# Router counts in two parts, the residual's base rows on another engine, and x asked for earlier, in a one-core attention and routing layer

## The chip, the core and the metric

The kernel runs on one core of a Trainium2 chip. A core has TensorE (matrix products, written PE in the profile, its weight loads PEld), VectorE (DVE), ScalarE (ACT), GpSimd (POOL) and SyncE (SP), which here only issues DMAs. Each engine runs its own queue of instructions in order, and semaphores tie the queues together. On-chip memory is SBUF; products are summed in PSUM, of which three banks (`ps_m`) are shared by the projections. The metric is the device time of one execution in microseconds (us), lower is better.

## The reference

The input x is 8 batches of 512 rows of 256. Cut to what matters:

```
x = x + attention(layernorm(x))        # 16 heads of 16; sigmoid scores, divided by their sum
n = layernorm(x)
scores = n @ w_router                  # one number per row
top = the 384 rows of a batch with the highest scores
out = n, with the rows in top replaced by gelu(n @ w_block)
x = x + out
```

So the last sum is, for each row, `x1 + n` where the row is not among the 384 and `x1 + gelu(...)` where it is. The kernel calls the first part the base: `base = n * passed + x1`, where `passed` is 1 for rows that keep n and 0 for the others, and `routed` is the opposite. Whether a row is among the 384 is found by counting, for each row, how many rows have a higher score.

## The kernel before

A batch is worked on in several steps at once. Step b computes the scores, sigmoids and weighted sums of batch b, and beside them the projections of batch b + 1 and the second half (output projection, second normalisation, router, block product, gelu, output) of batch b - 1. Steps 1 to 6 carry all of this; the profile calls nothing a step, but one takes about 44 us. Steps 2 to 5 are the body of a loop (`run_steps`), the others are written out. Step 7 is laid out in its own way (`last_step`).

There is no scheduler. Each engine's queue is written by hand, in `step` functions, one per engine. TensorE's jobs stand in a table (`QUAD_JOBS`): a step has eight quads of four score units, and jobs such as `("h", 1, -1)`, the block product's second half for batch b - 1, are attached to a quad. Each job names a PSUM bank and waits until the bank's last user has been read (`taken[...]`). The block product's second half waits for `taken["xt"]`, which VectorE's `lo_rows(b, 1)` (line 1228) signals; the next step's first projection, in the same bank, waits for `taken["h"]`, which VectorE's second `gelu` (line 1399) signals.

Products are computed in split form: a high part (a cast on ScalarE) and a low part, the difference (VectorE, or GpSimd for the attention rows). The normalised rows `xn2` of a batch are turned for the block product by way of memory: SyncE stores them (line 454), loads them back as blocks (`rows_from_memory`, line 465, four DMAs for each half), VectorE transposes the blocks (`turn_rows`, line 1220), ScalarE takes the high part (line 935), VectorE the low part (`lo_rows`, line 1228). The next batch's rows take the same way at a step's start: store (line 429), load of four DMAs (line 437), transposition (line 1205).

The router's counts are `count_higher` (lines 1371 to 1375), three instructions for each of four groups of 128 rows (two for the first). `choose` (lines 1384 to 1387) makes `routed` and `passed` from them. GpSimd's `residual_base` (lines 1767 and 1771) makes the base rows with four instructions of 512 columns; in step 7 VectorE does it (`last_base`, line 1409). `residual` (line 1361) adds the attention's result into `x1`, which SyncE had filled with x from memory (line 557), after the base rows of the batch before were made (`base_done`).

Of the kernel before, what the change touches and what calls it, by code (L numbers as in the profile page):

```python
# [22 lines left out]
ALU = mybir.AluOpType  # L23
# [3 lines left out]
P = 128  # L27
B, S, H = 8, 512, 256
HEADS = 16
D = H // HEADS  # L30
TC = S // P
# [67 lines left out]
def is_last(b):  # L99
    return isinstance(b, int) and b == LAST  # L100
# [44 lines left out]
def nth(b, per, i=0):  # L145

    return b * per + i + 1


def layer(nc, x, wq_t, wk_t, wv_t, wo_t, w_router, w_block, out):  # L150
# [3 lines left out]
    x_d = x.rearrange("b (s p) h -> b p s h", p=P)  # L154
    out_d = out.rearrange("b (s p) h -> b p s h", p=P)

    with ExitStack() as ctx:
# [3 lines left out]
        def sem(name):  # L161
            return ctx.enter_context(nc.semaphore(name))
# [35 lines left out]
        x1 = sb("x1", [P, TC, H])  # L198
# [77 lines left out]
        left_done = sem("left_done")  # L276
# [92 lines left out]
        def _(sp):  # L369
# [98 lines left out]
            def values(b, on):  # L468
# [22 lines left out]
                if on[0] and not (isinstance(b, int) and b == 0):  # L491
                    value["based"] = nth(b - 1, 2, 1)
# [16 lines left out]
            def step(b, on):  # L509
                value = values(b, on)  # L510
                first_batch = isinstance(b, int) and b == -1
                if "written" in value:
                    blocks_to_memory(value)
                if "written" in value and on[0] and not (isinstance(b, int) and b == 0):
                    blocks_from_memory(value)
# [38 lines left out]
                if on[0] and not is_last(b):  # L554
                    if "based" in value:
                        sp.wait_ge(base_done, value["based"])
                    sp.dma_start(x1[:, :, :], x_d[b]).then_inc(x1_in, 16)
# [566 lines left out]
        def _(dve):  # L1124
# [280 lines left out]
            def last_base(b, i):  # L1405

                dve.wait_ge(rank_done, nth(b, 4, 3))
                for t in (2 * i, 2 * i + 1):
                    op = nc.vector.scalar_tensor_tensor(base[:, t, :], xn2[:, t, :], passed[:, t:t + 1], x1[:, t, :],
                                                        ALU.mult, ALU.add)  # L1410
                op.then_inc(base_done, 1)
# [128 lines left out]
            def last_step():  # L1540
# [20 lines left out]
                last_base(b - 1, 0)  # L1561
# [4 lines left out]
                last_base(b - 1, 1)  # L1566
# [45 lines left out]
            def step(b, on):  # L1612
# [57 lines left out]
                if on[-1]:  # L1670
                    count_higher(b - 1, range(TC))
                    choose(b - 1)
                    lo_rows(b - 1, 0)
                    turn_rows(b - 1, 1)
                if isinstance(b, int) and b == LAST - 1:
                    split_rest(b + 1, 2)
# [6 lines left out]
                if on[-1]:  # L1683
                    lo_rows(b - 1, 1)
                if on[-1]:
                    normalise(b, 2)
                if isinstance(b, int) and b == LAST - 1:
                    split_rest(b + 1, 3)
                if on[-1]:
                    gelu_arg(b - 1, 0)  # L1690
                    gelu_arg(b - 1, 1)
                if first:
                    norm_1(1)
# [32 lines left out]
        def _(pool):  # L1726
# [35 lines left out]

            def residual_base(b, i):

                pool.wait_ge(rank_done, nth(b, 4, 3))
                chunks = slice(2 * i, 2 * i + 2)
                nc.gpsimd.tensor_tensor(base[:, chunks, :], xn2[:, chunks, :],  # L1767
                                        passed[:, chunks].unsqueeze(2).broadcast_to([P, 2, H]), ALU.mult
                                        ).then_inc(left_done, 1)
                pool.wait_ge(left_done, nth(b, 2, i))  # L1770
                nc.gpsimd.tensor_tensor(base[:, chunks, :], base[:, chunks, :], x1[:, chunks, :], ALU.add  # L1771
                                        ).then_inc(base_done, 1)
# [60 lines left out]
            def step(b, on):  # L1833
# [16 lines left out]
                if on[-1]:  # L1850
                    residual_base(b - 1, 0)
                    residual_base(b - 1, 1)
# [36 lines left out]
```

## Time and profile before

| | |
|---|---|
| time, median of 3 runs | 383.57 us (383.15 to 383.98) |
| the profiled execution | 383.11 us |
| its span | 381.3 us |
| granted TensorE clock, mean | 0.997 of full speed |
| PE busy | 358.1 us, 94% |
| DVE busy | 309.4 us, 81% |
| ACT busy | 314.3 us, 82% |
| POOL busy | 96.1 us, 25% |
| DMA queue q1 | 67.78 MB, 69.1% of 16 engines' span |

The span runs from the first instruction to the last; the rest of the execution's time lies around it. A busy share is a mean over the whole span. It does not say which engine is waited for at a given point; the waits and the timeline do. In a timeline row the bracket at the end gives how long the engine stood idle before the instruction and what ended that wait.

### The profile page before, as it was taken

How to read it: one execution, taken by the hardware profiler on the slowest of the kernel's cores; microseconds unless marked ns; L12 is line 12 of the kernel's file. 1: busy time of each engine (PE TensorE's matmuls, PEld its weight loads, DVE VectorE, ACT ScalarE, POOL GpSimd, SP SyncE). 2: the span in 40 equal slices, each digit the busy share in tenths (PEclk: the TensorE clock that was granted, in tenths of full speed). 3: DMA queues.
4: the chain of work that ended last, by engine and by line, in shares of the span. 5: the costliest groups of instructions: out<-in, count | busy, mean ns of one | idle time of the engine just before them, and what ended most of it. 6: DMA issues, size and time to landing. Idle time of an engine off the chain costs nothing.

```text
span 381.3 us, 8030 instructions
## 1 busy us (share of the span) xinstructions
PE 358.1 (94%) x2632; PEld 200.1 (52%) x2632; DVE 309.4 (81%) x938; ACT 314.3 (82%) x393; POOL 96.1 (25%) x93
## 2 busy tenths in 40 slices
PE   7999999998999998999989998999989999999982
PEld 7754444545454545444535463545455446567672
DVE  5964355789978999789988899789997896679897
ACT  4578888888879977889878989799779898988871
POOL 4010012005321073202530063210632034120233
PEclk9999999999999999999999999999999999999998
DMA  7479385859975995779948697769957679790011
GB/s 221 150 196 194 128 172 140 221 148 273 162 234 154 235 236 138 248 162 277 192 127 242 174 264 158 234 131 272 211 130 238 154 204 205 208 196 2 2 58 55
DMA packets 61082, 68.11 MB, mean 179 GB/s; under 512 B 29376, under 2 KB 46144, under 8 KB 61056
## 3 DMA queue, kind: packets, MB, share of 16 engines
q1 hardware_dynamic: 61056, 67.78, 69.1%
q8 instruction: 14, 0.23, 0.3%
q14 instruction: 12, 0.10, 0.1%
HBM read 39.98 MB, written 27.26 MB: 176 GB/s over the span
## 4 chain that ended last, share of the span: by engine, by line
issue 35%; PE 28%; DVE 18%; POOL 12%; DMA 3%; ACT 2%; SPq 1%; DVEq 0%; POOLq 0%
PE ps_m L587 8%; PE ps_o L730 7%; PE ps_s L707 4%; PE ps_o L779 4%; POOL base L1767 3%; PE ps_s L757 3%; POOL att_t L1760 3%; POOL base L1771 3%; DVE stats L1127 2%; POOL rstd L1755 2%; DVE xn L1193 2%; POOL rstd L1750 2%; ACT pr L962 1%; DVE h_out L1399 1%; DMA xn_blocks<-xn 1%
## 5 line engine op out<-in xcount | busy, mean ns | idle before, releaser
L962 ACT ACTIVATE pr<-ps_s 128x1024 f32<-128x1024 f32 x256 | 248.6, 1027 | 24.7 <-PE ps_s L707 19.5
L730 PE MATMUL ps_o<-pr,v_x 128*32 128x512 f32 x896 | 107.9, 598 | 0.3 <-DVE v_in L1347 0.2
L707 PE MATMUL ps_s<-qk_st 48*128 48x512 f32 x448 | 85.4, 453 | 1.3 <-ACT pr L962 0.6
L707 PEld LDWEIGHTS ps_s<-qk_st 48*128 48x128 f32 x448 | 36.5, 184 | 65.7 <-ACT pr L962 51.9
L730 PEld LDWEIGHTS ps_o<-pr,v_x 128*32 128x32 f32 x896 | 23.3, 109 | 50.1 <-issue 49.0
L1760 POOL TENSOR_TENSOR att_t<-att,att_t 128x512 fp32r<-128x512 f32 x13 | 16.7, 1288 | 108.7 <-ACT att_t L955 108.7
L1277 DVE TENSOR_TENSOR split<-ps_m,split 128x512 fp32r<-128x512 f32 x32 | 21.8, 680 | 11.9 <-ACT split L948 11.9
L587 PE MATMUL ps_m<-xn_t,wq 128*128 128x512 f32 x90 | 24.9, 412 | 5.6 <-DVE h_out L1399 5.6
L1755 POOL TENSOR_TENSOR rstd<-ve,minus_half 128x2 f32<-128x2 f32 x14 | 9.8, 702 | 79.8 <-DVE ve L1250 79.8
L587 PE MATMUL ps_m<-wv,xn_t 128*128 128x256 f32 x192 | 26.8, 289 | 0.0
L1319 DVE STREAM_TRANSPOSE o_x<-ps_o 128x512 f32<-128x512 f32 x28 | 19.9, 711 | 8.4 <-PE ps_o L730 7.8
L587 PEld LDWEIGHTS ps_m<-wv,xn_t 128*128 128x128 f32 x192 | 23.7, 188 | 5.3 <-issue 5.2
L948 ACT CAST split<-ps_m 128x512 fp32r<-128x512 f32 x32 | 18.9, 592 | 7.6 <-PE ps_m L587 6.8
L587 PE MATMUL ps_m<-xn_t,wk 128*128 128x512 f32 x90 | 24.3, 405 | 0.0
L1784 POOL TENSOR_TENSOR y_out<-base,h_out 128x512 f32<-128x512 f32 x14 | 18.0, 1289 | 25.0 <-DVE h_out L1399 20.2
L587 PE MATMUL ps_m<-wb,xn_t 128*128 128x256 f32 x144 | 19.9, 288 | 4.3 <-DVE xn_t L1228 4.3
L587 PE MATMUL ps_m<-wo,att_t 128*128 128x256 f32 x168 | 23.7, 290 | 0.1
L587 PEld LDWEIGHTS ps_m<-wo,att_t 128*128 128x128 f32 x168 | 20.9, 188 | 4.1 <-issue 3.9
L587 PEld LDWEIGHTS ps_m<-xn_t,wq 128*128 128x128 f32 x90 | 15.7, 188 | 13.7 <-DVE h_out L1399 7.7
L587 PEld LDWEIGHTS ps_m<-wb,xn_t 128*128 128x128 f32 x144 | 17.9, 188 | 7.1 <-issue 7.1
L587 PEld LDWEIGHTS ps_m<-xn_t,wk 128*128 128x128 f32 x90 | 16.1, 188 | 4.7 <-issue 1.0
L1325 DVE TENSOR_TENSOR att_x<-o_x,rden 128x256 f32<-128x256 f32 x28 | 17.1, 611 | 1.0
(153 smaller groups left out, 516.4 us busy)
## 6 DMA issues: line engine op xcount, KB each, us to landing
qk_st<-qk_parts SPq DMA_DIRECT2D x62, 256.0 KB, 4.4
qk_parts<-split SPq DMA_DIRECT2D x28, 512.0 KB, 4.6
qk_st<-qk_parts SPq DMA_DIRECT2D x62, 128.0 KB, 5.2
out<-y_out SPq DMA_DIRECT2D x15, 256.0 KB, 3.1
x_in<-in_L_attn_x SPq DMA_DIRECT2D x7, 512.0 KB, 5.4
x<-in_L_attn_x SPq DMA_DIRECT2D x7, 512.0 KB, 6.4
xn_blocks<-xn SPq DMA_DIRECT2D x6, 512.0 KB, 2.6
xn_b<-xn_blocks SPq DMA_DIRECT2D x24, 128.0 KB, 3.4
```

Of the source, the lines that this page charges most:

```text
L587: mm = nc.tensor.matmul(ps_out, left(l, c), right(r, c), start=c == 0 and n == 0, stop=c == HC - 1 and n == len(PASSES) - 1)
L707: mm = nc.tensor.matmul(ps_s[:, n % 2, tile * S:(tile + 1) * S], k_st[rows, pair, kc * P:(kc + 1) * P], q_st[rows, pair, :], start=True, s ...
L730: mm = nc.tensor.matmul(ps_o[j * VW:(j + 1) * VW, :], v_x[:, kc, GROUP * g + j, :], pr[:, p, kk, j, :], start=kc == 0, stop=kc == TC - 1)
L779: mm = nc.tensor.matmul(ps_o[j * VW:(j + 1) * VW, 0:Q], v_x[:, kc, GROUP * g + j, :], weights[:, j % 2, j // 2, :], start=kc == 0, stop=kc ...
L948: nc.scalar.copy(split_part(i, 0), ps_m[bank_of("qk", i, b)][:, :]).then_inc(part1, 1)
L962: nc.scalar.activation(pr[:, r % 2, kk, 2 * pair:2 * pair + 2, :].rearrange("p j q -> p (j q)"), ps_s[:, n % 2, :], ACT.Sigmoid, scale=SCA ...
L1277: nc.vector.tensor_tensor(split_part(i, 1), ps_m[bank_of("qk", i, b)][:, :], split_part(i, 0).bitcast(F32), ALU.subtract).then_inc(taken[" ...
L1319: nc.vector.transpose(o_x[:, :, :].rearrange("p c w -> p (c w)"), ps_o[:, :]).then_inc(o_turned, 1)
L1325: nc.vector.tensor_tensor(att_x[:, :, g % 2, :], o_x[:, :, 0:D], rden[:, g, :].unsqueeze(2).broadcast_to([P, BLOCKS, D]), ALU.mult).then_i ...
L1755: nc.gpsimd.tensor_tensor(rstd2[:, own], ve2[:, own], minus_half[:, own], ALU.pow).then_inc(rstd2_done, 1)
L1760: nc.gpsimd.tensor_tensor(att_t[:, 1, i, :], att[:, i, :], att_t[:, 0, i, :].bitcast(F32), ALU.subtract).then_inc(att_lo, 1)
L1784: nc.gpsimd.tensor_tensor(y_out[:, chunks, :], base[:, chunks, :], h_out[:, chunks, :], ALU.add).then_inc(out_ready, 1)
```

## The change

Three things are changed. In a step's work for batch b - 1, VectorE counts for the first two groups of rows, then makes the first half's low parts and transposes the second half's blocks, then counts for the other two groups; `choose` stands behind the second half's low parts. The base rows are made on VectorE, two instructions of 256 columns before and two behind the gelu's arguments, and no longer on GpSimd. SyncE asks for x for batch b - 1 at the head of step b, between the store and the load of the next batch's rows, and no longer at the end of step b - 1.

```diff
@@ SyncE
-                if on[0] and not (isinstance(b, int) and b == 0):
-                    value["based"] = nth(b - 1, 2, 1)
+                if on[-2]:
+                    value["based"] = nth(b - 2, 2, 1)
...
                 if "written" in value:
                     blocks_to_memory(value)
+                if on[-1] and not (isinstance(b, int) and b == B):
+
+                    if "based" in value:
+                        sp.wait_ge(base_done, value["based"])
+                    sp.dma_start(x1[:, :, :], x_d[b - 1]).then_inc(x1_in, 16)
                 if "written" in value and on[0] and not (isinstance(b, int) and b == 0):
                     blocks_from_memory(value)
...
-                if on[0] and not is_last(b):
-                    if "based" in value:
-                        sp.wait_ge(base_done, value["based"])
-                    sp.dma_start(x1[:, :, :], x_d[b]).then_inc(x1_in, 16)
@@ VectorE
                 if on[-1]:
-                    count_higher(b - 1, range(TC))
-                    choose(b - 1)
+
+                    count_higher(b - 1, (0, 1))
                     lo_rows(b - 1, 0)
                     turn_rows(b - 1, 1)
+                    count_higher(b - 1, (2, 3))
                 if isinstance(b, int) and b == LAST - 1:
                     split_rest(b + 1, 2)
...
                 if on[-1]:
+
                     lo_rows(b - 1, 1)
-                if on[-1]:
+                    choose(b - 1)
                     normalise(b, 2)
+                    base_rows(b - 1, 0)
                 if isinstance(b, int) and b == LAST - 1:
                     split_rest(b + 1, 3)
                 if on[-1]:
                     gelu_arg(b - 1, 0)
                     gelu_arg(b - 1, 1)
+                    base_rows(b - 1, 1)
@@ GpSimd
-                if on[-1]:
-                    residual_base(b - 1, 0)
-                    residual_base(b - 1, 1)
```

`base_rows` is `last_base` under a new name, with the body of before: `nc.vector.scalar_tensor_tensor(base[:, t, :], xn2[:, t, :], passed[:, t:t + 1], x1[:, t, :], ALU.mult, ALU.add)` for two values of t.

VectorE's queue in the loop's body, at the counts, as the difference of the two. `higher` and `count` are the counts' results, `s_row` the scores as a row, `xn_b` and `xn_c` the blocks before and behind the transposition.

```order
 L1375 SCALAR_TENSOR_TENSOR higher,count<-s_row,score,before 128x128
+L1228 TENSOR_TENSOR xn_t<-xn_c,xn_t 128x2x256
+L1217 REGISTER_ALU
+L1220 STREAM_TRANSPOSE xn_c<-xn_b 128x512
 L1371 TENSOR_SCALAR higher,count<-s_row,score 128x256
 L1373 TENSOR_SCALAR higher,count<-s_row,score 128x256
```

The first low parts and the second transposition now stand between the second and the third group of counts.

The same queue a little later, between the third normalisation and the statistics of the next batch but one; `gate_in` holds the gelu's arguments.

```order
 L1325 TENSOR_TENSOR att_x<-o_x,rden 128x16x16
+L1409 SCALAR_TENSOR_TENSOR base<-xn,passed,x 128x256 x2
 L1391 SCALAR_TENSOR_TENSOR gate_in<-gate_in,ps_m 128x512 x2
+L1409 SCALAR_TENSOR_TENSOR base<-xn,passed,x 128x256 x2
 L1175 ISA
 L1127 BN_STATS stats<-x_in 128x6 x4
```

Four instructions of 256 columns are new there, in two pairs.

SyncE's queue from the end of one turn of the loop to the head of the next, before. `x` is `x1`, `xn_blocks` the next batch's rows in memory.

```order
L557 DMA x<-in_L_attn_x 128x4x256
L362 UNCONDITIONAL_BRANCH
L362 ISA
L500 ISA x4
L500 REGISTER_ALU
L429 DMA xn_blocks<-xn 128x1024
L437 DMA xn_b<-xn_blocks 32x16x64 x4
```

And now (the lines up to there have moved by one):

```order
L361 UNCONDITIONAL_BRANCH
L361 ISA
L499 ISA x4
L499 REGISTER_ALU
L428 DMA xn_blocks<-xn 128x1024
L517 ISA
L517 DMA x<-in_L_attn_x 128x4x256
L436 DMA xn_b<-xn_blocks 32x16x64 x4
```

The load of x has gone from ahead of the store to between the store and the blocks' load.

## Rows read from the trace of the kernel before

**Rows 1.** Waits of the whole kernel: who, for whom, total us, times, longest.
```profile
PE ps_m L587 <- DVE h_out L1399: 5.6, 5, 1.1
PE ps_m L587 <- DVE xn_t L1228: 4.3, 5, 1.0
```

**Rows 2.** Timeline, PE, the end of step 3: start us, us, instruction, idle.
```profile
194.03 1.67 PE L587 MATMUL ps_m<-xn_t,wq 128*128 128x512 f32 x6 [1.10 <-DVE h_out L1399]
```

**Rows 3.** Timeline, DVE, step 3 from the split to the third normalisation.
```profile
173.58 0.69 DVE L1277 TENSOR_TENSOR split<-ps_m,split 128x512 fp32r<-128x512 f32 x1 [0.34 <-ACT split L948]
174.19 0.74 DVE L1373 TENSOR_SCALAR_CACHE_REDUCE higher<-s_row,score 128x512 bf16<-128x512 f32 x1
...
176.19 0.47 DVE L1371 TENSOR_SCALAR_CACHE_REDUCE higher<-s_row,score 128x256 bf16<-128x256 f32 x1
...
178.66 0.97 DVE L1386 TENSOR_SCALAR routed<-rank 128x4 f32<-128x4 f32 x1
...
179.61 0.68 DVE L1228 TENSOR_TENSOR xn_t<-xn_c,xn_t 128x512 fp32r<-128x512 f32 x1
...
181.60 1.51 DVE L1228 TENSOR_TENSOR xn_t<-xn_c,xn_t 128x512 fp32r<-128x512 f32 x1
...
184.36 1.29 DVE L1325 TENSOR_TENSOR att_x<-o_x,rden 128x256 f32<-128x256 f32 x1
```

**Rows 4.** Timeline, POOL, the same stretch.
```profile
178.32 1.29 POOL L1760 TENSOR_TENSOR att_t<-att,att_t 128x512 fp32r<-128x512 f32 x1 [11.11 <-ACT att_t L955]
...
181.27 1.29 POOL L1771 TENSOR_TENSOR base<-base,x 128x512 f32<-128x512 f32 x1
```

**Rows 5.** Last load of step 3's second half of rows: timeline, SP; DMA issues, us to landing.
```profile
173.86 0.45 SPq L465 DMA_DIRECT2D xn_b<-xn_blocks  x1
...
xn_b<-xn_blocks SPq DMA_DIRECT2D x1, 64.0 KB, 4.2
```

**Rows 6.** Timeline, DVE, elsewhere: the same kinds of instruction, and step 7's base rows.
```profile
91.02 0.17 DVE L1386 TENSOR_SCALAR routed<-rank 128x4 f32<-128x4 f32 x1
...
171.48 0.42 DVE L1325 TENSOR_TENSOR att_x<-o_x,rden 128x256 f32<-128x256 f32 x1
...
356.02 0.88 DVE L1409 SCALAR_TENSOR_TENSOR base<-xn,passed,x 128x256 f32<-128x256 f32 x2
356.82 0.44 DVE L1432 STREAM_TRANSPOSE o_x<-ps_o 128x256 f32<-128x256 f32 x1
```

**Rows 7.** Steps 1 and 2: counts' begin (DVE), last load (SP), us to landing.
```profile
85.52 0.73 DVE L1373 TENSOR_SCALAR_CACHE_REDUCE higher<-s_row,score 128x512 bf16<-128x512 f32 x1
...
129.95 0.73 DVE L1373 TENSOR_SCALAR_CACHE_REDUCE higher<-s_row,score 128x512 bf16<-128x512 f32 x1
...
86.93 0.45 SPq L465 DMA_DIRECT2D xn_b<-xn_blocks  x1
...
130.44 0.45 SPq L465 DMA_DIRECT2D xn_b<-xn_blocks  x1
...
xn_b<-xn_blocks SPq DMA_DIRECT2D x1, 64.0 KB, 3.8
```

**Rows 8.** Step 6: transposition and values (DVE), product (PE), last load (SP), landing.
```profile
312.78 0.70 DVE L1220 STREAM_TRANSPOSE xn_c<-xn_b 128x512 f32<-128x512 f32 x1
...
314.31 0.40 DVE L1347 COPY v_in<-ps_m 128x256 f32<-128x256 f32 x1
...
314.77 1.66 PE L587 MATMUL ps_m<-xn_t,wk 128*128 128x512 f32 x6
...
307.65 0.54 SPq L465 DMA_DIRECT2D xn_b<-xn_blocks  x1
...
xn_b<-xn_blocks SPq DMA_DIRECT2D x1, 64.0 KB, 4.6
```

**Rows 9.** Windows at a step's head: busy of PE, PEld, DVE, ACT, POOL; PEclk, DMA share, GB/s.
```profile
194.00:195.00 1.00, 0.97 (x4) 0.83 (x5) 0.96 (x2) 0.69 (x1) 0.85 (x1) 1.00 0.73 295
195.00:196.00 1.00, 1.00 (x5) 0.78 (x5) 0.93 (x3) 0.19 (x1) 0.44 (x1) 1.00 0.00 0
```

More of the change, by code:

```diff
@@ L275, in layer @@
         rank_done = sem("rank_done")
-        left_done = sem("left_done")
         base_done = sem("base_done")
@@ L1403, in gelu, with base_rows @@
                 op.then_inc(taken["h"], 1)
-            def last_base(b, i):
+            def base_rows(b, i):
                 dve.wait_ge(rank_done, nth(b, 4, 3))
@@ L1560, in last_step @@
                 choose(b - 1)
-                last_base(b - 1, 0)
+                base_rows(b - 1, 0)
                 half_normalise(5)
@@ L1565, in last_step @@
                 half_stats_2(0)
-                last_base(b - 1, 1)
+                base_rows(b - 1, 1)
                 half_normalise(6)
@@ L1684, in step @@
                     lo_rows(b - 1, 1)
-                if on[-1]:
+                    choose(b - 1)
                     normalise(b, 2)
+                    base_rows(b - 1, 0)
                 if isinstance(b, int) and b == LAST - 1:
@@ L1691, in step @@
                     gelu_arg(b - 1, 1)
+                    base_rows(b - 1, 1)
                 if first:
@@ L1761, in lo_attention @@
                                         ALU.subtract).then_inc(att_lo, 1)
[L1763 to L1772, printed above, removed]
             def output(b, i):
```

## The prediction

> **What bounds the kernel now.** I read the waits first. TensorE waits for VectorE at two places in each of five steps: for a product's second half of low parts (line 1228), 4.3 us in five waits, and for the gelu's release of a PSUM bank (line 1399), 5.6 us in five waits [rows 1]. Its row at 194.03 us shows the second: the first product of the next step had waited 1.10 us for `h_out` [rows 2]. TensorE is otherwise without a gap, so a step is TensorE's work plus these two stalls, about 1.9 us.
>
> Then I followed VectorE back from that release in the same step (the third, called step 3; steps 1 to 6 each carry the work of one earlier batch's router). The last place where it idled is 0.34 us before the split at 173.58, waiting for ScalarE, which had waited for TensorE's product [rows 3]. From there to the gelu at 194 it has nothing but its own queue, but for a short wait for GpSimd's root in front of the normalisation. So the loop that sets a step is: TensorE to the split, VectorE's queue to the second gelu, TensorE again. Whatever lengthens VectorE's queue between 174.19 and 194 lengthens the step by as much; what shortens it shortens the step until both stalls are gone. The reader is to see that VectorE's 81% busy share hides this: here it is the bound.
>
> What in that queue is not work? Three rows are much longer than their like. `routed` at 178.66 takes 0.97 us against 0.17 elsewhere; the second low parts at 181.60 take 1.51 against 0.68 for the same instruction at 179.61; `att_x` at 184.36 takes 1.29 against 0.42 [rows 3, 6]. Each ends when a GpSimd instruction ends: the one at 178.32 lasts to 179.61, the one at 181.27 to 182.56 [rows 4]; the third stands beside the last of the four base instructions. So GpSimd's four base instructions cost VectorE 0.83 + 0.87 = 1.70 us, and GpSimd's low attention part costs 0.80 at `routed`.
>
> **The change part by part.**
>
> GpSimd's base instructions go: minus 0.83 and minus 0.87, as above. Nobody waited for their result where it would hurt, so the 1.3 to 1.5 us that each takes on GpSimd are worth nothing else.
>
> `choose` moves behind the second low parts. Then GpSimd's low attention part, which ends at 179.61 [rows 4], no longer meets it: minus 0.80. It could meet a count instead; I take that at zero, since VectorE will be waiting or transposing then (below), with 0.8 as the other end.
>
> VectorE's base rows come: four instructions in a step. The last step already runs the same line on the same buffers: 0.88 us for two, and the next instruction starts 0.80 after them [rows 6]. Two pairs are plus 1.60 us. Both pairs stand in the queue before the second gelu, so nothing covers them. The Trainium skill ("Vector Engine (DVE) Microarchitecture Reference", section "Points that are easy to get wrong") says that such an instruction with two SBUF sources that are not bf16 runs at half its throughput. That rule speaks against the change; the row does not bear it out, since 0.88 us for two is what a pair costs here with both sources in SBUF. By the rule the pairs would cost another 1.60 us a step; the sum goes by the row.
>
> The counts are cut in two, and between them come the first low parts and the transposition of the second half of rows (`turn_rows(1)`). The first low parts find their input: they are due 2.00 us after the counts begin, at 176.19 [rows 3], and take 0.60, so VectorE stands at the transposition at 176.79. But that instruction reads what four DMAs bring. SyncE issues the last of them at 173.86, and it lands 4.2 us later, at 178.06 [rows 5]. In the kernel before the transposition comes at about 180.2, so this never showed. Now VectorE waits 178.06 - 176.79 = 1.27 us, in front of two counts, the values, the second low parts, `choose`, the head group and both base pairs, all of which could have run. This wait is bounded by zero below (landing in time) and by some 2.9 above (the sixth step, below).
>
> Step 3 in sum: 1.60 + 1.27 - 0.80 - 0.83 - 0.87 = plus 0.37 us. TensorE's first stall (0.8) goes, as the second low parts now end at about 182.2, but TensorE only arrives sooner at the second, which grows by that and by 0.37. What ends last stays the second gelu.
>
> The other steps differ in when the last DMA lands against the counts. Steps 4 and 5 repeat step 3 within 0.15 us: three steps at 0.37 are 1.1. Step 1: counts from 85.52, transposition due at 88.12, landing at 86.93 + 3.8 = 90.73, a wait of 2.61, so plus 1.71. Step 2: due at 129.95 + 2.60 = 132.55, landing at 130.44 + 4.2 = 134.64 (the landing time is that of step 3), wait 2.09, plus 1.19 [rows 5, 7]. Step 6 is bound otherwise: its second gelu is not waited for, but TensorE takes up the product at 314.77 as soon as the values (`v_in`, ended 314.71) are out of the bank. The transposition began at 312.78 and the values ended 1.93 later; now it begins when the rows land, 307.65 + 4.6 = 312.25 [rows 8], and the second pair of counts comes between, 2.15 us (it begins at 176.19 in step 3 and ends 0.3 ahead of `routed`) [rows 3]: 316.33, plus 1.62, straight onto TensorE.
>
> The first x for the residual is asked for at a step's head, behind the store of the normalised rows and ahead of the load of their blocks, on SyncE's queue. It issues in 0.4 us while SyncE waits for that store anyway. The 512 KB it moves come when the DMA engines have a hole: the window 195 to 196 shows share 0.00 between the store and the block load [rows 9]. VectorE waits for that block load, and has some 0.5 us of later idle time before the counts (the 0.34 of [rows 3] and a little ahead of a normalisation), so a delay up to 0.5 is free. At the 295 GB/s of the window before [rows 9] 512 KB take 1.8 us, so the load may finish up to 0.8 after the blocks would start. I take zero, with 0 and plus 0.5 a step as ends. The x itself is asked for well ahead of its reader, a fifth of a step later; I take it as landed. The Trainium skill ("DMA: Bandwidth & Descriptors", section "Queues, rings and completion order") states that each DMA engine takes descriptors in ring order. By that rule the blocks stand wholly behind x, and the cost is what of x is left over when they are issued. No row here shows two such loads back to back.
>
> Moving x away from the step's end gives nothing: SyncE waited there for the base rows and then for the next normalisation.
>
> **Sum.** 1.71 + 1.19 + 1.11 + 1.62 = 5.6 us. The profiled execution took 383.1 us (span 381.3 and 1.8 around it), so 388.7 us. The median of the runs shown is 383.6, half a us above it; I stay with the sum.
>
> **Rivals.**
>
> (a) The forecast: VectorE waits for the rows, 388.7, own range 386 to 392. For it: in steps 1 to 3 the rows land 5.2, 4.7 and 3.9 us after the counts begin, where VectorE arrives after 2.6, and nothing in the change touches the loads that precede them.
>
> (b) Faster: the rows land before VectorE gets there, by 176.8 in step 3. Then each of steps 1 to 5 gets 1.60 - 2.50 = minus 0.90, and step 6 nothing: 378.6. A step breaks even where the rows land 0.9 us after VectorE's arrival (1.60 + wait - 2.50 = 0). For it: with x away from a step's end the queue is less loaded, and the second stack load might go sooner. Against: x, issued at the end of a step, has long landed when these rows are loaded, late in the next. A landing about 1 us earlier than I have it gives 381 to 385.
>
> (c) Slower still: x pushes the blocks back by more than VectorE's idle time. From a delay of 0.5 us each further us costs a us in each of five steps; at 1.1 that is plus 3, 391.7. Against: the hole [rows 9].
>
> (d) The half-rate rule: 1.60 a step in five steps, 396.7. Against it stands the row of the very instruction.
>
> (e) The change does not do what it says: GpSimd's remaining instructions hit VectorE at other rows, so that only half of the 2.50 comes back. That is plus 1.25 in each of five steps, 394.9. Against: what is left is one low part, three roots and two outputs a step, at their old places.
>
> **How the numbers follow.** (a) 0.62, (b) 0.15 in full and 0.11 in part, (c) 0.08, (d) 0.01, (e) 0.03. The range from 381 to 392.5 takes in (a), most of the partial (b) and (c), and leaves out the full (b), (d) and (e). A difference of 0.2% (0.8 us) is about what a measurement can tell from none. Faster by that: full (b) and half of the partial, 0.22. Within it: 0.06. Slower: 0.72.
>
> **What would show it.** Right: in steps 1 to 5 the transposition at line 1220 shows idle time released by the DMA of `xn_b`, 1.1 to 2.6 us, in front of the second pair of counts. `routed`, the second low parts and `att_x` at their short durations (0.17, 0.68, 0.42). TensorE's wait for the low parts gone and its wait for `h_out` grown to over 2 us. The four base instructions at 0.44 each. Step 6's product waiting for `v_in`. Wrong: no idle before that transposition (then (b)); line 1205 waiting a us longer a step for its blocks (then (c)); TensorE's wait for `h_out` below 1.1 us.

## The result and the profile after

| | before | after |
|---|---|---|
| time, median | 383.70 us (383.15 to 383.98, 4 runs) | 391.48 us (390.62 to 393.76, 4 runs) |
| ratio after to before, 95% interval | | 1.021 (1.017 to 1.026) |
| the profiled execution | 383.11 us, span 381.3 | 390.62 us, span 388.8 |
| granted TensorE clock, mean | 0.997 | 0.992 (the other three executions 0.978 to 0.981) |

The change makes the kernel slower by 7.5 us between the two profiled executions and by 7.8 between the medians. The forecast was plus 5.6: the direction and the mechanism hold, and the size is about a quarter too small. First the page of the kernel after: its span, the busy shares, and the head of part 4, the chain that ended last.

```profile
span 388.8 us, 8026 instructions
...
PE 359.3 (92%) x2632; PEld 201.1 (52%) x2632; DVE 303.7 (78%) x962; ACT 314.6 (81%) x393; POOL 63.4 (16%) x69
...
PE 42%; DVE 20%; issue 13%; DMA 13%; SPq 6%; ACT 2%; POOL 2%; DVEq 0%; POOLq 0%; ACTq 0%
```

VectorE has taken over GpSimd's base rows and is yet busy for 5.7 us less than before (309.4): the stretches in which it stood inside an instruction while GpSimd ran had counted as busy. GpSimd falls from 96.1 to 63.4 us. All that got shorter, and the span grew. The last line says where to look: DMAs hold 13% of the chain, where they held 3% before.

The waits of the kernel after: who, for whom, total us, times, longest.

```profile
DVE xn_c L1205 <- DMA xn_b<-xn_blocks: 11.5, 6, 3.2
DVE xn_c L1220 <- DMA xn_b<-xn_blocks: 11.3, 6, 2.6
PE ps_m L587 <- DVE h_out L1399: 10.8, 5, 2.2
...
PE ps_m L587 <- DVE xn_t L1228: 3.3, 4, 1.6
PE ps_s L707 <- DMA qk_st<-qk_parts: 1.2, 2, 0.9
...
PE ps_m L587 <- DVE v_in L1347: 1.1, 1, 1.1
```

The second line is new: 11.3 us in six waits for the second half of rows. The wait for `h_out` has grown from 5.6 to 10.8 us, and that for the low parts fell only from 4.3 to 3.3 [rows 1]. The last two lines have grown from next to nothing: TensorE waits for a stack load in step 2 (0.85 us) and in step 6 (0.33), where before it had one such wait of 0.28, and for `v_in` in step 6.

Timeline of VectorE in the kernel after, step 4, the same work as in [rows 3]: start us, us, instruction, idle before it.

```profile
222.62 0.69 DVE L1277 TENSOR_TENSOR split<-ps_m,split 128x512 fp32r<-128x512 f32 x1 [0.33 <-ACT split L948]
223.23 0.74 DVE L1373 TENSOR_SCALAR_CACHE_REDUCE higher<-s_row,score 128x512 bf16<-128x512 f32 x1
...
225.23 0.69 DVE L1228 TENSOR_TENSOR xn_t<-xn_c,xn_t 128x512 fp32r<-128x512 f32 x1
...
227.62 0.71 DVE L1220 STREAM_TRANSPOSE xn_c<-xn_b 128x512 f32<-128x512 f32 x1 [1.70 <-DMA xn_b<-xn_blocks]
...
231.03 0.69 DVE L1228 TENSOR_TENSOR xn_t<-xn_c,xn_t 128x512 fp32r<-128x512 f32 x1
...
231.83 0.17 DVE L1386 TENSOR_SCALAR routed<-rank 128x4 f32<-128x4 f32 x1
...
233.34 0.42 DVE L1325 TENSOR_TENSOR att_x<-o_x,rden 128x256 f32<-128x256 f32 x1
233.68 0.87 DVE L1409 SCALAR_TENSOR_TENSOR base<-xn,passed,x 128x256 f32<-128x256 f32 x2
...
235.67 0.87 DVE L1409 SCALAR_TENSOR_TENSOR base<-xn,passed,x 128x256 f32<-128x256 f32 x2
```

Read it against [rows 3]. The first low parts begin 2.00 us after the counts and end near 225.9; the transposition begins at 227.62 after 1.70 us of idle time that ends with the DMA. The three rows that GpSimd had lengthened are short: 0.69 for 1.51, 0.17 for 0.97, 0.42 for 1.29. The base pairs cost 0.87 each. So every piece of the sum can be seen in one stretch, and the piece in brackets is paid ahead of all that follows.

Timeline of TensorE in the kernel after, at a stack's scores in step 2, at the ends of steps 2, 3 and 4 and at the low parts of step 4:

```profile
125.62 0.74 PE L707 MATMUL ps_s<-qk_st 48*128 48x512 f32 x4 [0.85 <-DMA qk_st<-qk_parts]
...
153.32 2.68 PE L587 MATMUL ps_m<-xn_t,wq 128*128 128x512 f32 x6 [2.18 <-DVE h_out L1399]
155.79 2.13 PE L587 MATMUL ps_m<-xn_t,wk 128*128 128x512 f32 x6
...
198.84 1.66 PE L587 MATMUL ps_m<-xn_t,wq 128*128 128x512 f32 x6 [2.20 <-DVE h_out L1399]
...
231.87 1.67 PE L587 MATMUL ps_m<-wb,xn_t 128*128 128x256 f32 x12 [0.38 <-DVE xn_t L1228]
...
243.70 1.67 PE L587 MATMUL ps_m<-xn_t,wq 128*128 128x512 f32 x6 [2.18 <-DVE h_out L1399]
```

The start of this product marks a step's end: 198.84 here, 194.03 in [rows 2]. From five such starts and the product of step 6 the six steps grew by 1.40, 2.12, 1.29, 0.64, 0.58 and 1.44 us, 7.5 in all, which is the whole difference. The second row shows what the forecast had not thought of: the six products that take 1.66 us at 198.84 take 2.68 at 153.32, behind the same stall. Windows of the kernel after around it (busy of PE, PEld, DVE, ACT, POOL; then PEclk, DMA share, GB/s):

```profile
154.00:155.00 1.00, 1.00 (x4) 0.72 (x3) 0.97 (x2) 0.00 (x0) 0.71 (x1) 0.50 0.87 245
...
156.00:157.00 1.00, 1.00 (x3) 0.79 (x3) 0.63 (x2) 0.90 (x2) 0.00 (x0) 0.50 0.60 142
157.00:158.00 1.00, 1.00 (x6) 0.53 (x6) 0.41 (x1) 0.25 (x2) 0.71 (x1) 0.98 0.50 114
```

The granted clock is 0.50, that is 1.2 GHz for 2.4, for 3.4 us behind a stall of 2.18 us; it falls when TensorE runs again, after 153.5. Below such a stretch is called a drop. Before, the only one was the last 4.6 us of the program. The other executions of the kernel after have a mean clock of about 0.98: a mean of c leaves 2 x (1 - c) of the span at half clock, so 2 x 0.02 x 388.8 = some 15 us. The same sum gives 6.2 for the profiled one, whose windows show 8.5 (3.4 here and the last 5.1), so it is a rough estimate. As far as it tells, they met more of these drops.

### The profile page after: what moved, and what is told of

Read it like the earlier page. It is cut to its first block, busy times and chain, and to the rows that moved or that the text cites. A ratio compares the mean times of both kernels' runs of the same rounds, so it can differ in the third digit from the quotient of the medians.

```text
span 388.8 us, 8026 instructions
## 1 busy us (share of the span) xinstructions
PE 359.3 (92%) x2632; PEld 201.1 (52%) x2632; DVE 303.7 (78%) x962; ACT 314.6 (81%) x393; POOL 63.4 (16%) x69
## 4 chain that ended last, share of the span: by engine, by line
PE 42%; DVE 20%; issue 13%; DMA 13%; SPq 6%; ACT 2%; POOL 2%; DVEq 0%; POOLq 0%; ACTq 0%
PE ps_m L587 14%; PE ps_o L730 13%; PE ps_s L707 8%; DMA xn_blocks<-xn 6%; DMA xn_b<-xn_blocks 6%; PE ps_o L779 3%; SPq L464 3%; PE ps_s L757 3%; ACT pr L962 2%; DVE xn L1193 2%; SPq L418 1%; DVE stats L1127 1%; SPq L436 1%; DVE v_in L1347 1%; DVE o_x L1319 1%
## 5 line engine op out<-in xcount | busy, mean ns | idle before, releaser
L587 PE MATMUL ps_m<-xn_t,wq 128*128 128x512 f32 x90 | 25.9, 425 | 10.9 <-DVE h_out L1399 10.8
L1754 POOL TENSOR_TENSOR rstd<-ve,minus_half 128x4 f32<-128x4 f32 x7 | 7.1, 1009 | 75.0 <-DVE ve L1144 75.0
```

The source lines that it names most:

```text
L587: mm = nc.tensor.matmul(ps_out, left(l, c), right(r, c), start=c == 0 and n == 0, stop=c == HC - 1 and n == len(PASSES) - 1)
```

## The experiments

| kernel | median (range, runs) | ratio to before (95%) |
|---|---|---|
| turn_rows behind all counts | 383.25 (382.16 to 385.19, 10) | 1.000 (0.999 to 1.001) |
| counts and `choose` as before | 384.72 (383.03 to 385.23, 10) | 1.003 (1.002 to 1.004) |
| before, only the counts cut | 387.07 (385.15 to 389.77, 4) | 1.011 (1.006 to 1.017) |
| before, only x at the head | 383.37 (382.49 to 384.08, 10) | 1.0005 (0.9995 to 1.0015) |
| rows' load ahead of a store | 385.59 (384.76 to 388.21, 6) | 1.007 (1.004 to 1.010) |
| gelu ahead of the values | 391.75 (389.83 to 394.29, 4) | 1.023 (1.017 to 1.028) |
| turn_rows behind, gelu ahead | 380.91 (380.14 to 381.18, 4) | 0.994 (0.992 to 0.996) |
| turn_rows behind, products in the stall | 381.93 (381.17 to 383.57, 8) | 0.997 (0.996 to 0.998) |
| after, products in the stall | 391.91 (388.61 to 394.27, 4) | 1.025 (1.020 to 1.029) |
| after, x at the step's end | 388.96 (387.86 to 391.71, 4) | 1.017 (1.014 to 1.020) |
| counts in three parts | 383.71 (381.73 to 384.55, 10) | 1.001 (0.999 to 1.002) |
| the same, rows' load ahead | 379.95 (377.68 to 381.30, 5) | 0.992 (0.989 to 0.995) |

The kernel before took 383.0 to 383.25 us beside each of them.

**Is it the place of the transposition?** One call of the kernel after moves, and all else stays.

```diff
                     count_higher(b - 1, (0, 1))
                     lo_rows(b - 1, 0)
-                    turn_rows(b - 1, 1)
                     count_higher(b - 1, (2, 3))
+                    turn_rows(b - 1, 1)
```

> The changed kernel with one call moved: the second half's transposition stands behind the second pair of counts, not ahead of it. Theory A (VectorE waits in its own queue for the rows' load, and a stall of TensorE at a step's end beyond 2 us sometimes drops its clock): the load has landed by the time VectorE gets there in steps 2 to 5, 0.5 and 0.7 us are left in steps 1 and 6; the 11.3 us of waits before the transposition fall to about 1, the stall for h_out falls from 2.2 to about 1.9 us or less, granted clock back above 0.995 but for the end; time 378.5 to 380.5. Theory B (the base rows on VectorE and x at the head are what costs, the wait only takes the place of other idle time): 388 to 391, with the wait gone and idle time turning up elsewhere.

It took 383.25 us: 8 us less than after, level with before. Its waits show no line for line 1220 at all. So theory A has the cause right, but its time, 378.5 to 380.5, is missed by 2.8 us, and its clock also (0.981 to 0.995 in ten executions); the rows below show why. First VectorE's timeline in step 3 of this kernel:

```profile
177.55 0.68 DVE L1228 TENSOR_TENSOR xn_t<-xn_c,xn_t 128x512 fp32r<-128x512 f32 x1
...
180.03 1.09 DVE L1375 SCALAR_TENSOR_TENSOR higher<-s_row,score,before 128x128 bf16<-128x128 f32 x1
...
181.05 0.70 DVE L1220 STREAM_TRANSPOSE xn_c<-xn_b 128x512 f32<-128x512 f32 x1
```

GpSimd's in the same stretch:

```profile
179.68 1.29 POOL L1764 TENSOR_TENSOR att_t<-att,att_t 128x512 fp32r<-128x512 f32 x1 [11.10 <-ACT att_t L955]
```

TensorE's at the end of step 2:

```profile
149.97 2.31 PE L587 MATMUL ps_m<-xn_t,wq 128*128 128x512 f32 x6 [1.88 <-DVE h_out L1399]
152.07 2.50 PE L587 MATMUL ps_m<-xn_t,wk 128*128 128x512 f32 x6
```

And windows over these two products, in the columns of the windows above:

```profile
150.00:151.00 1.00, 1.00 (x4) 0.84 (x5) 0.96 (x2) 0.00 (x0) 0.92 (x1) 0.85 0.89 272
151.00:152.00 1.00, 1.00 (x3) 0.78 (x3) 0.93 (x3) 0.00 (x0) 0.37 (x1) 0.50 0.90 238
```

The transposition comes without idle time. One count is long, 1.09 us for 0.34, while GpSimd's low attention part runs from 179.68 to 180.97: the collision that had lain on `routed` has moved to a count, 0.74 us, and does so in steps 2 to 6. In the kernel after the low attention part ran mostly beside the wait and the transposition. And TensorE's one stall of 1.88 us is followed by 0.50 of the clock again. In this profile three steps have such a stretch of 3.4 us and took 45.12, 45.15 and 45.13 us; the one without took 43.93. So a drop costs 1.2 us in this kernel, where no step waits for the second half of rows.

**Which part of the change costs?** Three kernels: the counts whole and ahead as before with base rows and x as after; the kernel before with the counts' cut and `choose` alone; the kernel before with x at the head alone.

```diff
-                    count_higher(b - 1, (0, 1))
+                    count_higher(b - 1, range(TC))
+                    choose(b - 1)
                     lo_rows(b - 1, 0)
                     turn_rows(b - 1, 1)
-                    count_higher(b - 1, (2, 3))
...
                     lo_rows(b - 1, 1)
-                    choose(b - 1)
```

> The changed kernel with the counts and the choice put back as one piece ahead of the low parts: only the base rows on VectorE and x at the head are left of the change. Theory A: no wait for the rows; base rows plus 1.6 us a step, minus 0.83 and 0.87 for the collisions with GpSimd's base rows, the collision at routed (0.8) stays: minus 0.1 us a step, time 382 to 384, no difference. Theory B (the base rows or x cost more than their rows say): 387 or more.

384.72 us, 1.6 more than before, and 0.7 above theory A's range. By the prediction's terms base rows on VectorE are 1.60 - 1.70 = minus 0.1 a step. In the profiled execution, at 383.03 us the fastest of the ten and level with before, the steps took 44.0 to 44.2 us but for one of 45.2, which has a drop of the clock behind a stall of 1.7 us. The three executions at a clock of 0.991 took 383.0 to 383.8 us, the seven at 0.985 or 0.986 took 384.4 to 385.2. So the loss in the median goes with more drops, by mean clocks and not by a profile of the slower ones.

```diff
-                    count_higher(b - 1, range(TC))
-                    choose(b - 1)
+                    count_higher(b - 1, (0, 1))
                     lo_rows(b - 1, 0)
                     turn_rows(b - 1, 1)
+                    count_higher(b - 1, (2, 3))
...
                     lo_rows(b - 1, 1)
+                    choose(b - 1)
```

> The kernel before with the counts cut in two and the choice moved, and nothing else: the base rows stay on GpSimd, x at the step's end. Theory A: the wait for the rows is there as in the changed kernel (1.3 to 2.6 us in each of six steps); the base rows on GpSimd start some 3 us later and collide with the third normalisation and the small instructions of the statistics instead of the low parts, so nothing or 0.8 us a step comes back: 386 to 390. Theory B (the base rows cause it): 383 to 384.

387.07 us, within theory A's range; the profiled execution took 386.28, span 384.5. VectorE's timeline in step 3 of the kernel before with only the counts cut:

```profile
180.70 0.71 DVE L1220 STREAM_TRANSPOSE xn_c<-xn_b 128x512 f32<-128x512 f32 x1 [1.93 <-DMA xn_b<-xn_blocks]
...
184.11 0.68 DVE L1228 TENSOR_TENSOR xn_t<-xn_c,xn_t 128x512 fp32r<-128x512 f32 x1
...
184.91 0.17 DVE L1386 TENSOR_SCALAR routed<-rank 128x4 f32<-128x4 f32 x1
...
186.62 1.29 DVE L1325 TENSOR_TENSOR att_x<-o_x,rden 128x256 f32<-128x256 f32 x1
```

The wait is there without any of the other parts. Two collisions are gone, since the moved rows no longer meet GpSimd, and `att_x` still meets its base row. By the prediction's terms that makes wait - 0.80 - 0.83: plus 0.98 and 0.46 in steps 1 and 2, about minus 0.4 in each of the next three and 1.62 in step 6, 2.0 in all. The span grew by 3.2; one drop of the clock lies in that (1.2, behind a stall of 1.90 us for low parts), and the first five waits are 10.3 us where 8.5 were reckoned.

```diff
+                if on[-1] and not (isinstance(b, int) and b == B):
+                    if "based" in value:
+                        sp.wait_ge(base_done, value["based"])
+                    sp.dma_start(x1[:, :, :], x_d[b - 1]).then_inc(x1_in, 16)
                 if "written" in value and on[0] and not (isinstance(b, int) and b == 0):
                     blocks_from_memory(value)
...
-                    sp.dma_start(x1[:, :, :], x_d[b]).then_inc(x1_in, 16)
```

> The kernel before with only x for the residual asked for at a step's head. Theory A: the load fills a hole of the DMA engines, the blocks land at most 0.5 us later and VectorE's idle time takes that up: 383 to 384.3. Theory C (x pushes the blocks back by more than the idle time, and this is the part of the slowdown above the forecast): 385 to 387, with the wait at line 1205 grown by over 3 us in all.

383.37 us, ratio 1.0005, with 11.8 us of waits for the next batch's rows where there were 10.8: in the kernel before, x at the head costs nothing. So the cut of the counts is the part that costs: alone 387.1 - 383.2 = 3.9 us, on top of the two others 391.5 - 384.7 = 6.8. Alone it also saves the 0.83 of the low parts' collision with a base row, and on top of the others there is no such collision left to save.

**Is x at the head free in the kernel after too?** The same edit undone there.

> The changed kernel with x for the residual asked for at a step's end again. Theory A (x at the head costs nothing): 390 to 392, waits for the rows as in the changed kernel. Theory C (x at the head delays the block load and what follows it, so that the rows of step 2 land later and the stack loads are waited for): 387 to 389, with the waits at lines 1205 and 1220 smaller by over 2 us in all.

388.96 us, ratio 1.012 to 1.022 against 1.017 to 1.026 of the kernel after: the intervals overlap, so 2.5 us is likely and not shown. Time, waits and stack loads are those of theory C. Waits of this kernel, whose line numbers are one lower:

```profile
DVE xn_c L1219 <- DMA xn_b<-xn_blocks: 9.6, 6, 2.4
DVE xn_c L1204 <- DMA xn_b<-xn_blocks: 8.6, 6, 3.1
```

Together 18.2 us for the second half of rows and for the next batch's rows, 22.8 in the kernel after, and no wait for a stack load. The two profiled executions differ by 1.8 us in span, though this one has two drops and the kernel after one. Of that, 0.84 lies in step 2, 0.55 in step 1 and 0.34 in step 4; steps 3 and 5 took the same within 0.03. So 512 KB ahead of the rows' loads probably cost something where these loads bind, and nothing measurable where they don't.

**Can the load be made earlier?** In the kernel after, on SyncE's queue:

```diff
-                    spill(value, 0)
                     rows_from_memory(value, 1)
+                    spill(value, 0)
```

> The changed kernel with one change on SyncE's queue: the load of the second half of rows is issued ahead of the store of the first split part (512 KB), not behind it. Theory A (what VectorE waits for is this load, and its landing is set by what stands ahead of it in SyncE's queue): it lands 1 to 2 us earlier, the wait ahead of the transposition falls from 11.3 us in six steps to below 5, time 383 to 387. Theory B (the landing is set by how early the rows themselves are stored, not by the queue): wait and time as in the changed kernel, 390 to 392.

385.59 us, as theory A had it, though the waits for the second half of rows fall only from 11.3 to 7.4, not below 5. The stall for `h_out` stays; TensorE's waits for the low parts and for `v_in`, 3.3 and 1.1 us in the kernel after, are gone with the earlier rows:

```profile
DVE xn_c L1220 <- DMA xn_b<-xn_blocks: 7.4, 6, 1.6
...
PE ps_m L587 <- DVE h_out L1399: 10.8, 5, 2.2
```

Of 8 us, 6 come back by a transfer alone, without moving anything on VectorE. That is the mechanism from its other side: what is waited for is the load, wherever VectorE stands.

**Can TensorE be let go sooner?** The gelu, which ends its last stall, ahead of the values, in the kernel after and in the one with the transposition behind:

```diff
-                if on[1]:
-                    take_values(b + 1, 1)
                 if on[-1]:
                     gelu(b - 1, 1)
+                if on[1]:
+                    take_values(b + 1, 1)
```

> The changed kernel with the second gelu ahead of the second values in VectorE's queue. Theory A (TensorE's stall at a step's end is the gelu's release of the bank, and the clock falls only behind the long stall): the stall is 0.7 us shorter in five steps (2.2 to 1.5), minus 3.4 us, and the drops of the clock at a step's head, 1.2 us each, become rare: 385 to 388, mean granted clock 0.995. Theory D (what counts is VectorE's total queue, and the order at its end does not matter): 390 to 392.

391.75 us: nothing, where 385 to 388 was forecast. The profiled execution has no drop; the other three, at 0.984 to 0.989, tell of some. Its waits:

```profile
DVE xn_c L1220 <- DMA xn_b<-xn_blocks: 16.5, 6, 4.0
DVE xn_c L1205 <- DMA xn_b<-xn_blocks: 15.2, 6, 2.8
...
PE ps_m L587 <- DVE h_out L1399: 7.5, 5, 1.5
PE ps_m L587 <- DVE xn_t L1228: 5.9, 5, 2.0
```

The stall for `h_out` fell by 3.3 us, and the two waits for rows grew by 8.9. VectorE came sooner to loads that land when they land.

> The transposition behind the second pair of counts, and the second gelu ahead of the second values. Theory A: the kernel with the transposition moved has steps of 43.9 us without a drop of the clock and 45.1 with one; with the gelu first each of five steps is 0.7 us shorter and the stall is 1.2 us, as before the change, where no drop was seen: 376 to 379, clock 0.995 or more. If the drops do not come from the stall: 379 to 381.

380.91 us, faster than before by 0.6% (0.4 to 0.8), and its clock is 0.998. The forecast of 376 to 379 is missed by 2. The time falls in the range that was given for drops that do not come from the stall, but the profile has no drop at a step's head. VectorE again came sooner to loads that were not there:

```profile
DVE xn_c L1205 <- DMA xn_b<-xn_blocks: 15.3, 6, 3.0
...
PE ps_m L587 <- DVE h_out L1399: 6.2, 5, 1.3
...
PE ps_s L707 <- DMA qk_st<-qk_parts: 2.0, 4, 0.7
```

The wait at line 1205 was 9.5 with the transposition alone moved; TensorE now waits for stack loads in four steps.

**Is the stall what lowers the clock?** Four products of constants were added to TensorE in the stall at a step's head (they go to a PSUM bank that nobody needs then; their result is not used).

```diff
                     if on[0]:
                         two_units(b, 4 * r + 2)
+                    if r == 0 and on[0] and on[-1] and not (isinstance(b, int) and b == 1):
+                        pe.wait_ge(taken["v"], nth(b, 2, 1))
+                        warm_up(4, ps_m[1][:, 0:P])
```

> The kernel with the transposition moved (383.3 us), and in TensorE's stall at the head of steps 2 to 6 four products of constants into a bank that has just been read, as soon as the second values are out of it: nothing of the computation changes and nothing on the path that sets the step, but the stall of 1.9 us is cut into about 1.0 and 0.3. Theory E (the clock falls after an unbroken stall of about 1.9 us): no drop at a step's head, time 379 to 381, granted clock 0.995. Rival (the drops have another cause): 383, clock 0.98 to 0.99.

In the kernel with the transposition behind: 381.93 us, 1.3 less than without the products, and its clock is 0.995 to 0.999 in all executions (0.981 to 0.995 without). The clock is theory E's; the time lies between theory E's 379 to 381 and the rival's 383. TensorE at the same place as above:

```profile
148.57 1.16 PE L581 MATMUL ps_m<-ident 128*128 128x128 f32 x8 [1.11 <-DVE v_in L1350]
149.49 1.64 PE L587 MATMUL ps_m<-xn_t,wq 128*128 128x512 f32 x6
150.96 1.55 PE L587 MATMUL ps_m<-xn_t,wk 128*128 128x512 f32 x6
```

The products of wq and wk take 1.64 and 1.55 us, not 2.31 and 2.50. No step has a drop. Extra work on the busiest engine made the kernel faster. The profiled execution is at 383.57 us the slowest of the eight and has the highest clock: in it VectorE waits 2.3 us for rows in steps 1 and 6. So the clock is not all that varies from one execution to the next.

> The changed kernel (391.5 us) with four products of constants in TensorE's stall at the head of steps 2 to 6, as soon as the second values are out of their bank. Theory E (the part of the slowdown above the forecast is the clock, which falls behind the unbroken stall of 2.2 us and costs 1.2 us each time): the stall is cut into 1.3 and 0.3, granted clock 0.995 or more in every run, time 387 to 389.5. Rival (that part is only the load's landing): 391 to 392.

In the kernel after the same products gave nothing: 391.91 us, though the clock is 0.991 to 0.993 in all four executions. The expectation missed. The profile has no drop at a step's head any more, but one of 3.4 us is left in step 1, behind a stall of 1.91 us for low parts at 95.52, so the clock was not wholly given back. And at this one clock the times run from 388.61 to 394.27: what sets them apart is not the clock. In the kernel after, step 3, which has the drop, waits 0.75 us for its rows, and steps 4 and 5, which have none, 1.70 and 1.66: what a drop delays is in part waited for anyway. That where the load's landing binds, a faster TensorE only changes who waits, fits this and is not shown beyond it.

**How many counts must cover the load?** The kernel of 380.91 us with its counts in three parts, then with the rows' load ahead of the store too:

```diff
-                    count_higher(b - 1, (2, 3))
+                    count_higher(b - 1, (2,))
                     turn_rows(b - 1, 1)
+                    count_higher(b - 1, (3,))
```

> The kernel with the transposition behind and the gelu first (380.9 us), with the transposition moved ahead of the fourth group's counts: counts for groups 0 and 1, low parts, group 2, transposition, group 3. VectorE gets to the transposition about when the rows land (178.0 in step 3), and the two-source count no longer meets GpSimd's low attention part (0.74 us in each of six steps). Theory A: minus 0.7 us in steps 1 to 5 where the landing allows it: 377.5 to 380. If the loads (rows, stack) now bound the step, as they did with the gelu first in the changed kernel, the gain is taken back by waits for them: 380 to 382.

383.71 us: 2.8 slower, and outside both ranges. The wait is back, 8.7 us at line 1220, and waits for stack loads come to 4.2.

> The same with the load of the second half of rows ahead of the store of the first split part in SyncE's queue. In the changed kernel that took 4 us off the waits for the rows. If the rows' landing is what is left: 377 to 379, and faster than without it. If the stack loads, whose data are stored later by it, are what is left: 380 to 382.

379.95 us, 0.8% faster than before (0.5 to 1.1), the fastest of all, though its interval meets that of the kernel of 380.91. It is 3.8 us faster than without the load moved, and lies between the two ranges forecast. Its waits:

```profile
DVE xn_c L1205 <- DMA xn_b<-xn_blocks: 14.5, 6, 2.9
...
PE ps_m L587 <- DVE h_out L1399: 4.1, 5, 0.9
...
DVE xn_c L1220 <- DMA xn_b<-xn_blocks: 1.7, 2, 0.9
PE ps_s L707 <- DMA qk_st<-qk_parts: 1.6, 2, 1.1
```

VectorE's transposition in step 3:

```profile
175.56 0.71 DVE L1220 STREAM_TRANSPOSE xn_c<-xn_b 128x512 f32<-128x512 f32 x1
```

Five stalls of 0.8 to 0.9 us are left, and the transposition comes one group of counts earlier and still finds its rows in steps 2 to 5. The load of the next batch's rows (line 1205) is the longest wait left.

## Why the prediction was right and where it was not

**The bound: right.** TensorE, the split, VectorE's queue to the second gelu, TensorE. The kernels that took the wait out of that queue, or never had it, have shorter stalls of TensorE for VectorE and shorter steps. One limit was missing: with the gelu first the queue was shorter too, and waits for loads took it all back.

**GpSimd's collisions: right in size, with two misreadings.** Minus 0.83, 0.87 and 0.80 were read off [rows 3, 6]; the rows after are 0.69, 0.42 and 0.17 as forecast. But not each of the three ended when GpSimd's did: the low parts begun at 181.60 ended at 183.11, 0.55 us behind GpSimd's 182.56, so they were held and then worked. And in step 1 `routed` was short already (91.02 in [rows 6]); there a count with two sources was held, 1.38 us for 0.35, which takes 0.23 of step 1's term. The other end of the third, a count held up, was taken at zero "since VectorE will be waiting or transposing then". That holds in the kernel after but for one count in step 3 (0.4 us); with the wait gone the count is held up by 0.74.

**Base rows on VectorE: right.** 0.87 us for two, where 0.88 stood in [rows 6]; with the counts left whole this part and x together cost 0.3% in the median and nothing in the execution with one drop. The rule from the Trainium skill ("Vector Engine (DVE) Microarchitecture Reference", section "Points that are easy to get wrong"), that two SBUF sources that are not bf16 halve the throughput of such an instruction, would have made it 1.7 us; the trace does not agree.

**The wait for the rows: right in place and, in sum, in size.** Forecast 2.61, 2.09 and three times 1.27; measured 2.56, 2.30, 0.75, 1.70 and 1.66 (8.97 against 8.51), and 2.28 in step 6. That the sum is so close is in part luck: step 3 is short and steps 4 and 5 are long, by about as much. Moving that one call takes all of the loss back, moving the load takes 6 of 8 us back.

**The steps' sum: too small by 1.9 us.** Forecast 1.71, 1.19, 0.37 three times, 1.62; measured 1.40, 2.12, 1.29, 0.64, 0.58, 1.44. Three terms were mis-sized.

- Step 2, 0.93 short. Most of it is the 0.85 us for a stack load at 125.62, for which the sum had no term. TensorE was not early there: it came 17.8 us after the step's first product, 17.7 before. With x back at the step's end this wait is gone; with x at the head and the counts whole it is not there either. So it takes more than x, and what makes that stack late is not settled.
- Step 3, 0.92 short. The prediction let TensorE's stall at a step's end grow from 1.1 to over 2 us and priced that at nothing. The clock fell behind it, 1.2 us by the steps of the first experiment, and VectorE's wait, 0.75 for 1.27, gave 0.5 of it back. Another 0.4 is a count beside GpSimd's low attention part (rows below). Other executions met the drop more often, but whether that is the rest between profile and median and the wide spread is open: the three at 0.978 to 0.981 took 391.08 to 393.76 us, and with the products in the stall the spread was as wide at one and the same clock.
- Steps 4 and 5, 0.27 and 0.21 short. The rows landed 0.4 later against VectorE than reckoned. "I take zero" for x at the head is the step to suspect in step 4: undone, its wait is 1.36 and it grew by 0.30 us. In step 5 it is not: its wait is 1.67 without x as well. Over all steps waits for rows fell by 4.6 us and the median by 2.5, but the intervals overlap. In the kernel before the same edit is free, as forecast. How much of the 1.9 is x stays open.

VectorE's count and GpSimd's low attention part in step 3 of the kernel after:

```profile
183.76 0.74 DVE L1375 SCALAR_TENSOR_TENSOR higher<-s_row,score,before 128x128 bf16<-128x128 f32 x1
...
183.05 1.29 POOL L1764 TENSOR_TENSOR att_t<-att,att_t 128x512 fp32r<-128x512 f32 x1 [11.11 <-ACT att_t L955]
```

Steps 1 and 6 came out 0.31 and 0.18 below their terms.

**What of the tell-tales did not show.** TensorE's wait for the low parts was to go; 3.3 us of it stayed (1.57, 0.99, 0.38, 0.34), for the second low parts stand in VectorE's queue behind the same wait for rows. Steps 1 and 2, with the longest waits, keep the longest of these stalls.

**Rivals.** Rows in time: excluded by the bracket at line 1220. Other collisions: the one count of step 3. x pushing the blocks: line 1205 waits 11.5 us for 10.8, far from a us a step, but 8.6 with x back at the end, so x does push them by up to 0.5 us a step, the upper end that the prediction gave and took at zero. The half-rate rule: excluded by the pairs of 0.87.

## What to carry to other kernels

Before an instruction that reads a load is moved forward in an in-order queue, set its new start against the landing of the load's last part; if it is early, everything behind it pays, whether or not it needs the load. A cut that lets a consumer go sooner is worth only what the next load in line allows, so look at who waits for DMAs after each gain. Price a stall of TensorE that grows, too: here stalls of 1.7 us and more lost the clock in some steps, and a shorter stall, or work put into it, kept it in the kernel with the transposition behind. In the kernel after, which waits for rows, the same work in the stall brought no time back.

## What the runs showed of the hardware

**The clock behind a stall.** Stalls of 1.7 to 2.2 us were followed, in some steps and not in others, by 3.4 us at 0.50 of the clock, at 1.2 us each where no load was waited for; two of these stalls (1.90 and 1.91 us) were those for low parts. No profile whose stalls at a step's head were 1.53 us or less showed one there. The other three executions of the kernel after with the gelu first, at 0.984 to 0.989, have no profile, and are likely to have had some. With the stall cut to 1.11 us by four products there is none in the profile, and the mean clocks of the eight executions, 0.995 to 0.999, leave room for one at most. What decides between a stall of 2.2 us with and one without a drop (153.32 and 198.84) the runs do not show.

**Which VectorE instructions GpSimd holds up.** Beside GpSimd's 1.29 us `att_t`, a count with two SBUF sources went from 0.34 to 1.09 us in the kernel with the transposition behind, and from 0.35 to 1.38 in step 1 of the kernel before; the transposition in the kernel with only the counts cut (180.70, while GpSimd ran from 180.21 to 181.50) kept its 0.71. The Trainium skill ("GPSIMD Engine Reference", section "Key points") names contention with VectorE's instructions that have two SBUF inputs or use both ports: for the count the trace agrees.
